# Where the raw columns of the scan stage are computed, and narrow products on two column groups of TensorE

**Profiler page.** One profiled execution on the slowest core, in us unless ns is written; L12 is line 12 of the kernel. 1 busy time (PEld: TensorE's weight loads), 2 busy tenths in 40 slices (PEclk: granted clock), 3 DMA queues, 4 the chain that ended last, 5 costly groups with the idle time before them and its releaser, 6 DMA issues.

```text
span 1744.8 us, 24735 instructions; the slowest of 8 cores (1736.4 to 1744.8 us)
## 1 busy us (share of the span) xinstructions
PE 1690.6 (97%) x8345; PEld 748.7 (43%) x8512; DVE 1009.1 (58%) x1507; ACT 563.4 (32%) x906; POOL 206.8 (12%) x188
## 2 busy tenths in 40 slices
PE   5999999999999999999997999999999999999998
PEld 2444444444444444444444443444444444444443
DVE  5733725517427336255263077778777877777885
ACT  2322213222222222132220156444434353534430
POOL 4000000000000000000011014222222222222000
PEclk9999999999999999999999999999999999999999
DMA  8991002011020010020377720121121212121112
GB/s 175 182 175 62 25 13 73 13 29 69 1 73 25 13 61 25 13 73 13 85 132 141 125 87 25 61 84 62 51 82 45 85 61 85 61 85 61 61 61 115
DMA packets 39243, 120.69 MB, mean 69 GB/s; under 512 B 4304, under 2 KB 12496, under 8 KB 36560
## 3 DMA queue, kind: packets, MB, share of 16 engines
q1 hardware_dynamic: 29904, 83.97, 13.9%
q0 software_dynamic: 9216, 35.14, 12.2%
HBM read 120.67 MB, written 33.55 MB: 88 GB/s over the span
## 4 chain that ended last, share of the span: by engine, by line
PE 92%; DMA 5%; issue 1%; ACT 1%; POOL 0%; DVE 0%; SPq 0%; ACTq 0%; POOLq 0%; DVEq 0%
PE ps L397 25%; PE ps L543 25%; PE ps L497 23%; PE ps L549 12%; PE ps L387 2%; PE ps L528 2%; DMA g<-gout 2%; DMA winT<-w_int 1%; DMA Wi<-wi 1%; PE ps L373 1%; PE ps L451 1%; PE ps L380 1%; DMA xh<-x 1%; PE ps L455 0%; PE ps L443 0%
## 5 line engine op out<-in xcount | busy, mean ns | idle before, releaser
L397 PE MATMUL ps<-xnT_s,Wi 128*128 128x512 bf16 x1999 | 451.7, 381 | 5.4 <-issue 2.2
L543 PE MATMUL ps<-xnTB,W_in 128*128 128x512 bf16 x1989 | 445.5, 379 | 8.9 <-issue 4.6
L497 PE MATMUL ps<-Wo,h 128*128 128x512 bf16 x1999 | 446.5, 379 | 2.6
L397 PEld LDWEIGHTS ps<-xnT_s,Wi 128*128 128x128 bf16 x2048 | 195.7, 98 | 255.6 <-issue 30.7
L543 PEld LDWEIGHTS ps<-xnTB,W_in 128*128 128x128 bf16 x2048 | 194.6, 98 | 257.5 <-issue 32.6
L497 PEld LDWEIGHTS ps<-Wo,h 128*128 128x128 bf16 x2048 | 199.0, 98 | 236.7 <-issue 2.4
L855 ACT ACTIVATE r<-ps 128x1024 bf16<-128x1024 f32 x128 | 130.8, 1023 | 327.7 <-PE ps L387 181.9
L549 PE MATMUL ps<-W_out,ybf 128*128 128x512 bf16 x1015 | 229.2, 379 | 0.5
L694 DVE SCALAR_TENSOR_TENSOR v<-ps,w2r 128x1024 bf16<-128x1024 f32 x128 | 150.8, 1220 | 113.6 <-PE ps L387 113.6
L361 POOL COPY hcar<-hb 128x1 f32<-128x1 f32 x112 | 161.9, 1445 | 437.3 <-DVE hb L804 437.3
L682 DVE TENSOR_TENSOR h<-r,w1r 128x1024 bf16<-128x1024 bf16 x128 | 87.3, 683 | 214.8 <-ACT r L855 214.7
(11 more groups left out here) (85 smaller groups left out, 818.2 us busy)
## 6 DMA issues: line engine op xcount, KB each, us to landing
xo<-x SPq DMA_DIRECT2D x32, 512.0 KB, 3.6
out<-xo SPq DMA_DIRECT2D x32, 512.0 KB, 2.6
xb<-x SPq DMA_DIRECT2D x28, 512.0 KB, 6.8
Wi<-wi POOLq DMA_DIRECT2D x16, 512.0 KB, 37.6
xnT<-xnT_s SPq DMA_DIRECT2D x8, 1024.0 KB, 7.0
Wo<-wo POOLq DMA_DIRECT2D x16, 512.0 KB, 81.9
g<-gout SPq DMA_DIRECT2D x16, 512.0 KB, 4.3
W_in<-w_in POOLq DMA_DIRECT2D x16, 512.0 KB, 7.5
```

The lines of the kernel that those rows point to most:

```text
L397: mm = pe.matmul(bank(4 * (g % 2) + q), Wi[:, c:c + 128], xnT[:, kc * T:(kc + 1) * T], start=(opens and kc == 0), stop=(kc == KC - 1), ski ...
L497: mm = pe.matmul(bank(4 * half + b), h[:, fc * T + b * 128:fc * T + (b + 1) * 128], Wo[:, (32 * half + fc) * 512:(32 * half + fc + 1) * 51 ...
L543: mm = pe.matmul(bank(4 + j % 3), W_in[:, c:c + 128], xnTB[t % 2][:, kc * T:(kc + 1) * T], start=(kc == 0), stop=(kc == KC - 1))
```

**Starting point.**

- time, median of 3: 1746.68 us (1746.28 to 1747.05)
- profiled execution's own time: 1746.66 us
- span of its slowest core: 1744.8 us (all cores 1736.4 to 1744.8)
- TensorE matmul busy: 1690.6 us, 97%
- VectorE busy: 1009.1 us, 58%
- ScalarE busy: 563.4 us, 32%
- GpSimd busy: 206.8 us, 12%
- granted TensorE clock, mean: 0.996 to 0.998 on all cores
- chain that ended last: PE 92%, DMA 5%

**Computes.**

```python
# per core: x [4096, 1024]; 8 cores, one sequence each
xn = layernorm(x)
# recurrent branch
xz = xn @ W_in                      # [4096, 4096]
xi, z = split(xz)
proj = xi @ W_xp                    # [4096, 129]
delta = softplus(proj[:, :1])
B = proj[:, 1:65] @ W_B             # [4096, 2048]
C = proj[:, 65:] @ W_C
a = exp(delta * -exp(A_log))        # one value per token
h = scan(h_t = a_t * h_{t-1} + (B * xi)_t)
s = ((C * h + D * xi) * silu(z)) @ W_out
# gate branch: 4 experts with shared Wi, Wo and rank-4 updates, top 2 by softmax
logits = xn @ Wg.T + bg;  w = top-2 weights
low = xn @ A[e].T                   # 4 experts x rank 4
out = sum_e w[e] * relu(xn @ Wi.T + low[e] @ B[e].T) @ Wo.T
g = silu(out)
return x + s * g
```

**Change tried.**

- `low` and the delta product have 64 weight columns in place of 128. Their 8 passes over the contraction alternate between the column groups 0 to 63 and 64 to 127 (`tile_position=(0, 64*j)`), each accumulating 4 passes into its own half of the partitions. ScalarE copies the bank to SBUF, and VectorE adds the halves crosswise (two additions of 64 partitions), so that all partitions hold the full sum.
- The fold steps move: four into the second down half of the tile before the last (banks 0 to 3), four into the first half of the last tile (banks 4 to 7). The loads of winT move with them, ahead of or between the loads of W_in.
- In the scan stage the raw B and C columns of the next tile are made after period 3 and delta after period 4, both in bank 6; `xz` alternates between two banks (4 and 5) in place of three. The decay chain on ScalarE comes after period 5, from SBUF; GpSimd's sum comes after chunk 11 in place of chunk 9.
- The last 4 chunks of each down half run bank by bank.

```diff
@@ -32,8 +32,12 @@
 AT_L2 = 4
 AT_TR = (12, 20)
 AT_LOW = 25
-AT_FOLD = 12
 AT_BC0 = 12
+
+
+AT_FOLD6 = {2: 0, 4: 1, 16: 2, 20: 3}
+AT_FOLD7 = {8: 4, 10: 5, 22: 6, 25: 7}
+TAIL = 28
 
 
 def build_program():
...
@@ -134,7 +139,7 @@
         winT = [at(f"winT{i}", MC * 128, BF16, r_x + 4096 * i) for i in range(2)]
         Wxp = at("Wxp", MC * 129, BF16, r_xn)
         WproBC = at("WproBC", KC * 128, BF16, r_mx)
-        WproD = at("WproD", KC * 128, BF16, r_mx + 2048)
+        WproD = at("WproD", KC * 64, BF16, r_mx + 2048)
 
         W_in = at("W_in", 32768, BF16, r_wi)
         W_out = at("W_out", 16384, BF16, r_wo0)
...
@@ -332,17 +340,19 @@
                 pool.wait_ge(s_xn, NB * NT)
                 load_wint(0)
                 load_wint(1)
+                for kc in range(2, 6):
+                    pool.wait_ge(s_fold, kc - 1)
+                    load_wint(kc)
                 for mc in range(MC):
                     if mc % 2 == 0:
                         pool.wait_ge(s_upq, NG * (NT - 1) + mc // 2 + 1)
-                    if mc == MC - 2:
-                        pool.wait_ge(s_xl[0], 16)
+                    if mc == MC - 1:
+                        for kc in range(6, KC):
+                            pool.wait_ge(s_fold, kc - 1)
+                            load_wint(kc)
                     pool.dma_start(out=W_in[:, mc * 2048:(mc + 1) * 2048], in_=win_d[mc]).then_inc(s_wi[mc], 16)
                 pool.wait_ge(s_tile, 9 * NT)
                 pool.dma_start(out=WBC[:], in_=wbc_d).then_inc(s_wbc, 16)
-                for kc in range(2, KC):
-                    pool.wait_ge(s_fold, kc - 1)
-                    load_wint(kc)
                 pool.wait_ge(s_dn, 8 * (NT - 1) + 4)
                 for i in range(4):
                     pool.dma_start(out=W_out[:, i * 4096:(i + 1) * 4096], in_=wout_d[i]).then_inc(s_wo[i], 16)
@@ -359,7 +369,7 @@
                         if t + 1 < NT:
                             pool.wait_ge(s_hs, n + 1)
                             pool.tensor_copy(hcar[:, mc:mc + 1], hb[n % 2][:, T - 1:T]).then_inc(s_hc, 1)
-                        if mc == 9 and t + 1 < NT:
+                        if mc == 11 and t + 1 < NT:
                             softplus(t + 1)
 
 
@@ -377,8 +387,10 @@
                 def low(t, bk):
                     pe.wait_ge(s_xt, NB * (t + 1))
                     for kc in range(KC):
-                        mm = pe.matmul(bank(bk), Apad[:, kc * 128:(kc + 1) * 128], xnT[:, kc * T:(kc + 1) * T],
-                                       start=(kc == 0), stop=(kc == KC - 1))
+                        j = kc % 2
+                        mm = pe.matmul(bank(bk)[64 * j:64 * j + 64, :], Apad[:, kc * 64:(kc + 1) * 64],
+                                       xnT[:, kc * T:(kc + 1) * T], start=(kc < 2), stop=(kc >= KC - 2),
+                                       tile_position=(0, 64 * j), skip_group_check=True)
                     mm.then_inc(s_low, 1)
 
                 def rank_pass(g, src, opens):
@@ -414,8 +426,10 @@
                             pe.wait_ge(s_v2, 16 * t + 2 * (g - 2) + 1)
                         elif t > 0:
                             pe.wait_ge(s_g, 8 * (t - 1) + 4 * g + 4)
+                            if t == NT - 1 and g == 0:
+                                pe.wait_ge(s_fcp, 2 * len(AT_FOLD6))
                         elif g == 1:
-                            pe.wait_ge(s_lsb, 1)
+                            pe.wait_ge(s_lsb, 2)
                         base(t, g, 0, True)
                         base(t, g, 1, True)
                         if g >= 2:
@@ -437,24 +451,32 @@
                     if kc == 0:
                         pe.wait_ge(s_wxp, 16)
                     pe.wait_ge(s_wit[kc % 2], 16 * (kc // 2 + 1))
-                    if kc >= 4:
-                        pe.wait_ge(s_fcp, 2 * (kc - 3))
                     for i in range(MC):
-                        mm = pe.matmul(bank(4 + kc % 4)[:, 0:129], winT[kc % 2][:, i * 128:(i + 1) * 128],
+                        mm = pe.matmul(bank(kc)[:, 0:129], winT[kc % 2][:, i * 128:(i + 1) * 128],
                                        Wxp[:, i * 129:(i + 1) * 129], start=(i == 0), stop=(i == MC - 1))
                     mm.then_inc(s_fold, 1)
 
-                def raw_bc(t):
+                def raw_bc(t, bk):
 
                     pe.wait_ge(s_xl[t % 2], 16 * (t // 2 + 1))
                     for kc in range(KC):
-                        mm = pe.matmul(bank(0), WproBC[:, kc * 128:(kc + 1) * 128], xnTB[t % 2][:, kc * T:(kc + 1) * T],
+                        mm = pe.matmul(bank(bk), WproBC[:, kc * 128:(kc + 1) * 128], xnTB[t % 2][:, kc * T:(kc + 1) * T],
                                        start=(kc == 0), stop=(kc == KC - 1))
                     mm.then_inc(s_bcm, 1)
+
+                def raw_delta(t, bk):
+
                     for kc in range(KC):
-                        mm = pe.matmul(bank(1), WproD[:, kc * 128:(kc + 1) * 128], xnTB[t % 2][:, kc * T:(kc + 1) * T],
-                                       start=(kc == 0), stop=(kc == KC - 1))
+                        j = kc % 2
+                        mm = pe.matmul(bank(bk)[64 * j:64 * j + 64, :], WproD[:, kc * 64:(kc + 1) * 64],
+                                       xnTB[t % 2][:, kc * T:(kc + 1) * T], start=(kc < 2), stop=(kc >= KC - 2),
+                                       tile_position=(0, 64 * j), skip_group_check=True)
                     mm.then_inc(s_dlm, 1)
+
+                def down_pass(half, fc, b):
+                    return pe.matmul(bank(4 * half + b), h[:, fc * T + b * 128:fc * T + (b + 1) * 128],
+                                     Wo[:, (32 * half + fc) * 512:(32 * half + fc + 1) * 512],
+                                     start=(fc == 0), stop=(fc == 31), skip_group_check=True)
 
                 def down(t):
                     last = t == NT - 1
...
@@ -481,23 +503,32 @@
                                         transposes(NB * (t + 1) + 3, 7)
                                     if fc == AT_LOW:
                                         low(t + 1, 4)
-                                elif fc >= AT_FOLD and fc % 2 == 0 and (fc - AT_FOLD) // 2 < KC:
-                                    if fc == AT_FOLD:
+                                elif fc in AT_FOLD7:
+
+                                    if AT_FOLD7[fc] == 4:
                                         pe.wait_ge(s_v2, 16 * t + 16)
-                                    fold((fc - AT_FOLD) // 2)
+                                    fold(AT_FOLD7[fc])
                                 if fc % 2 == 0:
-                                    pe.wait_ge(s_h, 16 * t + fc // 2 + 1)
+                                    pe.wait_ge(s_h, 16 * t + fc // 2 + 1 if fc < TAIL else 16 * t + 16)
                             else:
+                                if t == NT - 2 and fc in AT_FOLD6:
+
+                                    if AT_FOLD6[fc] == 0:
+                                        pe.wait_ge(s_g, 8 * t + 4)
+                                    fold(AT_FOLD6[fc])
                                 if fc == AT_BC0 and last:
                                     pe.wait_ge(s_g, 8 * t + 4)
-                                    raw_bc(0)
+                                    raw_bc(0, 0)
+                                    raw_delta(0, 1)
                             if t == 0 and fc % 4 == 0:
                                 pe.wait_ge(s_wo[8 * half + fc // 4], 16)
-                            for b in range(NB):
-                                mm = pe.matmul(bank(4 * half + b), h[:, fc * T + b * 128:fc * T + (b + 1) * 128],
-                                               Wo[:, (32 * half + fc) * 512:(32 * half + fc + 1) * 512],
-                                               start=(fc == 0), stop=(fc == 31), skip_group_check=True)
-                                if fc == 31:
+                            if fc < TAIL:
+                                for b in range(NB):
+                                    down_pass(half, fc, b)
+                            elif fc == TAIL:
+                                for b in range(NB):
+                                    for f in range(TAIL, 32):
+                                        mm = down_pass(half, f, b)
                                     mm.then_inc(s_dn, 1)
 
 
@@ -511,15 +542,13 @@
                     down(t)
 
 
+
                 def bc(t, p):
                     if p == 0:
                         pe.wait_ge(s_bcr, t + 1)
                         if t == 0:
                             pe.wait_ge(s_wbc, 16)
-                            pe.wait_ge(s_dl, 2)
-                    elif p == 5 and t + 1 < NT:
-                        pe.wait_ge(s_bcr, t + 2)
-                        pe.wait_ge(s_dl, 4 * (t + 1) + 2)
+                            pe.wait_ge(s_dls, 2)
                     if 8 * t + p > 0:
                         pe.wait_ge(s_bce, 4 * (8 * t + p))
```

(115 more changed lines are left out.)

**Effect.** The edit cost 0.88% of the run time.

The changed kernel takes 1762.06 us (1761.18 to 1763.75), against 1746.87 us of the kernel before beside it: ratio 1.0088, 95% interval 1.0071 to 1.0106, 15 us slower. The span of the profiled execution is 1759.7 us against 1744.8 us. In some executions the cores of one die show a lower granted clock and the time is longer; all times and ratios given here are from executions without that.

What follows compares the result with a forecast made beforehand. TensorE, working in order at about 0.22 us a pass, was taken to bound both stages. The terms -12.5 - 13 - 1 + 20 + 4 + 4 gave +1.5 us; leaning upwards, it predicted 1750.5 us, range 1738 to 1763.

Steps and rivals of the forecast that it cites:

- The wait behind the chain: Scan stage: TensorE waits for bank 4 behind the decay chain, 3.3 us in each of tiles 1 to 6, 6.8 in tile 0.
- The terms of the sum: Whole kernel: -12.5 - 13 - 1 + 20 + 4 + 4 = +1.5 us against the kernel before.
- the doubt about the column groups: Low and delta products: side-by-side run of column groups was unseen here, only inferred from row groups, so the forecast leaned upwards.
- the 1761 us: Whole kernel: time forecast if the column groups of the narrow products don't run side by side.
- The narrow products on two column groups: Low and delta products: sixteen of 8 passes each cost four passes less, 0.87 us, some 13 us in all.
- The waits for winT: Fold steps: moved to where their loads should have landed, which ends most of the 12.5 us of waits.
- The 4 us allowance: VectorE additions, later GpSimd sum and thin slack of two banks: 4 us added, an estimate without a row.
- The strongest way to faster: Scan stage, tiles 1 to 6: three-microsecond waits don't come, as ScalarE gets through the chain under TensorE's passes; 1728 us.
- the 4 us for tile 0: Scan stage, tile 0, no output unit: TensorE waits 6.8 us in place of 3.1, 4 us more.

**Why the prediction was right in direction and range, and 12 us too low.**

The main cause of the measured outcome: the decay chain of ScalarE, one block of 7.7 us (from the first table load to the first eviction behind it; 7.4 us before), now meets a queue of TensorE of 7.6 us in place of 12.7 us. The raw products, 3.5 us, have moved ahead of it, and a bank of xz, 1.7 us, is gone. TensorE waits seven times for the eviction of xi, 28.4 us in all where it waited 3.3 us at this place before, and after each wait the granted clock falls, so that the next 16 passes take 4.8 to 6.4 us in place of 3.5. With the scan stage put back alone the kernel took 1728 to 1730 us; with the chain left out, 1719 to 1722 us; with a third bank lent behind the chain, 1749 us; with the waits filled by unread passes, 1748 to 1750 us; the changed kernel took 1762 us. The bank was tried by itself, the move of the raw products was not; its share is read from the queue.

Point by point:

- **The wait behind the chain was right, mechanism and size.** The prediction counted 10.8 us of ScalarE from the end of xz against 7.5 us of TensorE's queue, and gave 3.3 us for tiles 1 to 6 and 6.8 us for tile 0. The trace after shows six waits of 3.57 to 3.64 us and one of 6.84 us; ScalarE took 11.1 us and TensorE's queue 7.6. Against the waits of before the growth was foretold as 24 us, and was 25.1 us for the waits on the chain (28.4 less 1.7 and 1.6).
- **The step that failed: a wait was priced as idle time alone.** After the seven waits 16 passes took 6.27, 5.14, 4.98, 6.37, 5.14, 5.07 and 4.76 us, 37.7 us together, where seven times 3.46 are 24.2 us: 13.5 us that no term held. In the stretch behind one wait the granted clock was 0.67 (part of it at 1.2 GHz), with 1.00 ahead of it (2.4 GHz). That this is the waits' doing was shown, not only seen: with unread passes in the same places the waiting stayed as long, the clock stayed at 1.00, and 12 to 13 us came back. The terms of the sum gave 1748.2 us, 13.9 us under the measured 1762.1, so this term alone is as large as the miss. The forecast of 1750.5 us stood 2.3 us above the sum because of the doubt about the column groups, which the trace removes. The longest wait for winT that the change took away, 8.3 us, had 1.2 us of such passes behind it; the shorter ones, up to 1.4 us, had none.
- **The range held by luck.** Its upper end of 1763 us covers the 1761 us that the prediction gave for column groups that don't run side by side. That case didn't come; the slow passes, which no term held, filled the place.
- **The narrow products on two column groups: right, a little smaller.** The forecast was 0.87 us for each of sixteen, inferred from row groups. The trace shows 0.99 us in place of 1.73 from the first pass to the pass behind, and 0.09 us more ahead of the product, so 0.65 us each, and 1.5 us for the first low product, which ran at the low clock (1.85 us in place of 3.37): about 11 us in all, not 13 to 14. The difference arises where TensorE goes from full-width passes to the two groups and back: it is there with one change of group in the program as with seven. With seven of the eight passes on one group a product took 1.63 us and the kernel 11.4 us more. The gain does not hang on the order: with the four passes of one group ahead of the four of the other the time was 1762.2 us, the same. The Trainium skill, "TensorE: Matmul & The Clock Gate", section "The mechanism", says that a load of weights for a row group that is not in conflict, or into the background weight buffer, is pulled ahead of matmuls in flight. In the regrouped product the loads for the first two pairs of passes all began within 0.05 us, while the first pair was running, which agrees. The same section says that the matmuls themselves start in program order without reordering. With that, the regrouped product would need about seven pitches, 1.6 us; it took 1.00 us, and with seven passes on one group the last pass of the program started ahead of three others. So here the measurement decides against it.
- **The waits for winT: right.** 12.5 us of them went. On the slowest core it was 12.5 us; on the others 8.6 to 10.9 us. The moved fold steps met one new wait, 2.2 us, for the four evictions that free their banks. These stand behind the gate's chain and began 8.7 us after the start of the low product, against 8.0 us before the change. So the additions on VectorE, 1.4 us less the 0.7 us by which the product itself is shorter, explain about 0.7 us of the wait, and the new place of the fold steps, two chunks into the second half, the rest; this was read from the traces and not tried.
- **The 4 us allowance for the additions, the later sum on GpSimd and the thin slack of two banks: wrong place.** Its size is near the new wait of the fold steps with the slow passes behind it, 2.2 and 1.6 us, but that is luck, as the estimate had no row. With the chain left out and two banks kept, no wait for an xz bank shows. The lost bank matters only where the chain blocks: lending a third one there took the waits from 28.4 to 19.6 us and the time to 1749.2 us.
- **The strongest way to faster, 1728 us, if the waits don't come:** they came. With the chain left out there were none, and the kernel took 1719 to 1722 us, 7 us less than this price. The price still held the 4 us for tile 0 and the 4 us allowance, and these went as well.

The ledger of the scan stage, +33.5 us: waits for evictions and for the chain +25.1, passes at the low clock +13.5, seven delta products of 0.65 us less -4.5, together +34.1; a wait of 1.1 us at the stage's first xz, for an eviction of the gate, went as well, which leaves +33.0. Of the gate stage's -18.6 us, 12.5 are the waits for winT and about 7 the low product and the first delta product, less the new wait of 2.2 us; the slow passes add 0.4 us (1.6 in place of 1.2), and the first transposes began 1.1 us sooner, with their DMA. These parts were read from the traces and not tried by themselves.

**What to carry to other kernels.**

Before a block of work moves on an engine that empties banks, count what the matmul engine has queued behind it, from the rows: banks times the time of a group, and whatever stands between. A product that moves out of this queue uncovers as much as a bank that is lost. In this kernel the seven waits of 3.6 to 6.8 us cost nearly one and a half times their length, since many passes behind them ran at half the clock. Where such a wait can't be removed, unread passes in its place gave back the second part.

Products with 64 weight columns can share the array by column groups. Eight such passes took 1.30 us in place of 1.94, with their ends counted, and in the two orders tried the time was the same, as long as both groups got the same share.

**What the runs showed of the hardware that was not expected.**

- With a third bank lent behind the chain, four of six waits of 2.3 to 2.4 us were followed by passes at the low clock (8 passes in 2.90 us after a wait of 2.40 us), and two were not (8 passes in 1.72 us after 2.33 us).
- TensorE pairs passes of different column groups across at least four places of the program: with all four passes of one group ahead of the four of the other, the eight took 1.00 us, by turns 0.99. With seven on one group and the last on the other, the last started 0.68 us after the first, ahead of three that precede it; the eviction that waits for the product's one signal still began behind all eight, 1.86 us after the first start.
- Going from full-width passes to two column groups and back cost 0.09 us on the way in and about as much on the way out.
- A wait filled with unread passes costs no more than the wait: 127 extra passes, and the kernel is 12 to 13 us faster for them.
